# All four cross attentions ahead of the self attentions, small mask products, normalising on GpSimd: a gated attention block with a mixture of experts on eight cores

## The chip, the cores and the metric

One Trainium2 chip, all 8 of its cores. The batch of 32 sequences is split, four sequences to a core, and no core needs another's result. The metric is the device time in microseconds of the slowest core.

## What is computed

Each sequence has 128 tokens of 256 numbers. In the reference (cut to what matters):

```python
# first attention ("A" in the kernel): 16 heads of 16, keys and values from ctx_1024
q = split_heads(layernorm(x) @ Wq.T + bq); k, v = split_heads(ctx @ Wk.T + bk), split_heads(ctx @ Wv.T + bv)
s = where(mask, -1e9, q @ k.T / 4);  a = softmax(s) @ v
x = x + tanh(g_xattn) * (a @ Wo.T + bo)
# second attention ("B"): causal, rotary queries and keys, on y = layernorm(x)
q, k = rope(y) @ Wq.T + bq, rope(y) @ Wk.T + bk;  v = y @ Wv.T + bv
x1 = layernorm(y + softmax(causal(q @ k.T / 4)) @ v @ Wo.T + bo) * w + b
# mixture of 8 experts, the best two of each token
gates = softmax(x1 @ gate_w.T + gate_b); top2 = top_k(gates, 2)
m = sum over top2 of gates * (x1 @ expert_w.T + expert_b)
x = x + tanh(g_ffn) * (layernorm(x1 + m) * w + b)
```

All arithmetic is float32 or, where an operand is split in a high and a low part, three products of the 32-bit reduced type.

## The kernel before, in words

A tile is one sequence: 128 tokens on the 128 partitions, 256 numbers along. A core has tiles 0 to 3. Each tile goes through two attentions, called A and B, and the expert stage. Each engine has its own program, a list of calls written out by hand in an order that the author chose, with semaphores between the engines; the names below are the functions of these lists. Nothing is looped, and each engine takes its list strictly from the top, so what stands behind a waiting call waits too. The order of the attentions is the table PHASES (line 39): A0, A1, A2, B0, A3, B1, B2, B3.

One attention of a tile runs as follows. TensorE makes queries and keys (`A_q`, `A_k` or `B_q`, `B_k`), ScalarE writes their high parts (`queries`, `keys_high`), VectorE the queries' low part and GpSimd the keys' low part (`keys_low`, line 1331, tile k_lo). The score matrix of 16 heads fills four PSUM banks, four heads to a bank. `seed` (line 370) writes the mask into a bank as a product of the identity with the mask, both bfloat16, 128x128 by 128x512; there are four seeds to a tile, and each waits only for the exponentials of its own bank of the attention before. `scores` (line 386) adds the products, 32 rows deep, a strip of rows to a bank. VectorE takes the maxima of a bank (`maxima`), ScalarE the exponentials (`exponentials`, line 693), TensorE transposes the probabilities (`transpose_probs`), ScalarE copies them back (`probs_copy`), TensorE multiplies with the values in strips of 32 columns (`attend`). The sums of the exponentials come from ScalarE for two banks and from GpSimd (`sum_quarters`) for two; `inverse_sums` on VectorE, `inverse_rows` on GpSimd and `inverse_t` on TensorE turn them into a factor that `divide` applies. `project_o` and `finish_a` or `finish_b` end the attention; finish_b(t) writes u_n (line 1000).

Layer norms: VectorE takes the statistics (`stats_x` and so on), GpSimd makes the inverse root (`inverse_root`, two instructions, tile rstd), VectorE applies them: `apply_x` and `apply_y` with one 128x256 instruction (`normalise`, line 889), `apply_u` and `apply_v` with two. After `apply_y`, `rope_even` on VectorE and `rope_odd` and `rope_sum` on GpSimd make the rotary operand.

The expert stage of a tile: `u_t` transposes its input, `gate` makes the logits, `gate_logits` adds their bias, `gate_rank` (line 1019) counts for each expert how many others beat it or equal it with a lower number, with five small VectorE instructions on 128x64, `gate_choice` writes the tile `gates` (line 1045). `transpose_gates` and `bias` on TensorE and eight `expert_sum` on VectorE (line 1051) follow, which take the results of four `expert_pair` (six 512-wide products each, line 293). Four PSUM banks serve all of this; WORK_USES (line 42) says who takes which bank in which order, and `take_work` waits for the one before to be done with it. The weights of the experts are split by ScalarE (`expert_high`) and GpSimd (`expert_low`).

At the start TensorE runs 18 products of ones (`warm_up`, line 304) in three portions, between which it makes A_k(0) and A_x_t(0).

## Time and profile before

| | us |
|---|---|
| median of 3 runs (lowest, highest) | 125.66 (125.19, 125.74) |
| the profiled execution, its own time | 125.32 |
| its span on the slowest core, from first to last instruction | 123.6 |
| spans of the eight cores | 120.8 to 123.6 |
| busy: TensorE, its weight loads | 111.7, 85.3 |
| busy: VectorE, ScalarE, GpSimd | 97.4, 79.0, 75.1 |

Busy time counts instructions of an engine while they run; matmul ends are modelled and overlap. All times below count from the first instruction on the slowest core, core 1. The profile names a tile without its number, and a line is that of the kernel before.

### The profile page before, as it was taken

To read this page: it belongs to the slowest core of one execution; us is meant where nothing else is said; L and a number is where in the kernel's file an instruction comes from. 1 tells how busy PE (TensorE), PEld (TensorE's weight loads), DVE (VectorE), ACT (ScalarE), POOL (GpSimd) and SP (SyncE) were. 2 spreads that over 40 slices of the span, in tenths; PEclk is the share of its full clock that TensorE was granted. 3 is DMA by queue.
4 is the path that set the end of the run, shared out by engine and by line. 5 is a ranking of instruction groups with operands and counts; after the bars stand their busy time and mean duration, and the time that the engine had idled before them with its cause. 6 is when DMAs were issued, how large, how long until landed. Compare 5 with 4: busy or idle time off the path is not lost. (4 is left out here: it accounts for less than half of the span.)

```text
span 123.6 us, 2994 instructions; the slowest of 8 cores (120.8 to 123.6 us)
## 1 busy us (share of the span) xinstructions
PE 111.7 (90%) x990; PEld 85.3 (69%) x990; DVE 97.4 (79%) x254; ACT 79.0 (64%) x295; POOL 75.1 (61%) x137
## 2 busy tenths in 40 slices
PE   7998999999999999999999999299999999989800
PEld 2376986887887879666878887188786867767500
DVE  6426994897869569953898999996999999889962
ACT  2122999999999999899999999157982020100000
POOL 3346779998899998999979978436650040022020
PEclk9999999999999999999999999958999999999996
DMA  3899996699000000000000000000000001000111
GB/s 83 192 279 255 242 219 204 176 257 239 24 0 5 0 0 5 0 3 0 5 0 0 0 5 0 0 5 3 3 0 0 0 0 48 0 0 0 45 42 42
DMA packets 4063, 7.36 MB, mean 60 GB/s; under 512 B 712, under 2 KB 2384, under 8 KB 3792
## 3 DMA queue, kind: packets, MB, share of 16 engines
q1 hardware_dynamic: 3616, 6.97, 21.6%
q10 hardware_dynamic: 432, 0.20, 0.6%
q8 instruction: 8, 0.13, 0.4%
q14 instruction: 7, 0.06, 0.2%
HBM read 6.65 MB, written 0.52 MB: 58 GB/s over the span
## 5 line engine op out<-in xcount | busy, mean ns | idle before, releaser
L702 ACT ACTIVATE probs<-bank,neg_max_A 128x128 f32<-128x128 f32 x64 | 20.3, 428 | 0.5 <-DVE neg_max_A L961 0.5
L702 ACT ACTIVATE probs<-bank,neg_max_B 128x128 f32<-128x128 f32 x64 | 20.5, 434 | 0.0
L712 ACT ACTIVATE probs_t<-bank 128x512 f32<-128x512 f32 x32 | 19.5, 709 | 0.2
L406 PE MATMUL bank<-ident,probs 128*128 128x128 f32 x128 | 18.5, 275 | 0.0
L406 PEld LDWEIGHTS bank<-ident,probs 128*128 128x128 f32 x128 | 14.8, 141 | 3.5 <-issue 1.6
L1255 POOL TENSOR_SCALAR var_eps<-mean_var 128x1 f32<-128x1 f32 x8 | 1.5, 191 | 25.1 <-DVE mean_var L875 25.0
L1051 DVE SCALAR_TENSOR_TENSOR scratch<-bank,gates,scratch 128x256 f32<-128x256 f32 x32 | 15.3, 477 | 1.8 <-PE bank L293 0.4
L293 PE MATMUL bank<-w_experts_hi,u_hi 128*128 128x512 f32 x32 | 13.7, 429 | 0.6 <-DVE scratch L1051 0.5
L1342 POOL TENSOR_TENSOR inv_sums<-probs 128x256 f32<-128x256 f32 x16 | 11.6, 727 | 4.3 <-ACT probs L702 3.6
L293 PE MATMUL bank<-w_experts_hi,u_lo 128*128 128x512 f32 x32 | 12.7, 397 | 0.0
L293 PE MATMUL bank<-w_experts_lo,u_hi 128*128 128x512 f32 x32 | 12.6, 395 | 0.0
L961 DVE TENSOR_REDUCE neg_max_B<-bank 128x4 f32<-128x512 f32 x16 | 10.6, 680 | 2.4 <-PE bank L397 2.4
L961 DVE TENSOR_REDUCE neg_max_A<-bank 128x4 f32<-128x512 f32 x16 | 10.5, 679 | 1.8 <-PE bank L397 1.8
L1296 POOL TENSOR_TENSOR w_experts_lo<-w_experts_f,w_experts_hi 128x512 fp32r<-128x512 f32 x8 | 10.6, 1323 | 1.2 <-ACT w_experts_hi L736 1.2
L1334 POOL TENSOR_TENSOR k_lo<-scratch,k_hi 128x512 fp32r<-128x512 f32 x8 | 10.2, 1279 | 1.5 <-ACT k_hi L691 1.5
L425 PE MATMUL bank<-probs_t,values 128*32 128x128 f32 x256 | 9.7, 278 | 0.0
L702 ACT ACTIVATION_READ_ACCUMULATOR probs<-bank,neg_max_B 128x1 f32 x32 | 9.5, 300 | 0.0
L702 ACT ACTIVATION_READ_ACCUMULATOR probs<-bank,neg_max_A 128x1 f32 x32 | 8.6, 282 | 0.0
L293 PEld LDWEIGHTS bank<-w_experts_hi,u_hi 128*128 128x128 f32 x32 | 6.2, 192 | 3.0 <-issue 1.6
L1344 POOL TENSOR_TENSOR scratch<-inv_sums 128x128 f32<-128x128 f32 x16 | 7.3, 457 | 1.3
L726 ACT ACTIVATE gates_t<-bank 128x128 f32<-128x128 f32 x4 | 1.1, 278 | 10.9 <-PE bank L453 10.9
L956 DVE SCALAR_TENSOR_TENSOR scratch<-bank,cols,head_mask 128x256 f32<-128x256 f32 x16 | 6.9, 471 | 1.3 <-PE bank L286 1.2
(129 smaller groups left out, 287.3 us busy)
## 6 DMA issues: line engine op xcount, KB each, us to landing
w_experts_f<-in_experts SPq DMA_DIRECT2D x2, 1024.0 KB, 8.6
rows_B<-in_rows_B SPq DMA_DIRECT2D x1, 772.0 KB, 11.1
x_in<-in_x SPq DMA_DIRECT2D x4, 128.0 KB, 6.4
out<-x_in SPq DMA_DIRECT2D x4, 128.0 KB, 2.1
ctx_t<-in_ctxT SPq DMA_DIRECT2D x3, 128.0 KB, 6.6
rows_A<-in_rows_A SPq DMA_DIRECT2D x1, 257.0 KB, 7.3
w_Ak<-in_Ak SPq DMA_DIRECT2D x1, 256.0 KB, 4.3
w_Aq<-in_Aq SPq DMA_DIRECT2D x1, 256.0 KB, 5.7
```

The source lines that it names most:

```text
L293: done = pe.matmul(out_ap, l, r, start=n == 0, stop=n == len(terms) - 1)
L406: done = pe.transpose(bank[:, i * P:(i + 1) * P], probs[prob_slot(tag, t)][:, b * GROUP + i, :], ident[:])
L425: done = pe.matmul(bank[strip:strip + STRIP, c * P:(c + 1) * P], values[t][:, head_of(b, i), :], probs_t[prob_slot(tag, t)][:, b * GROUP + ...
L702: done = act.activation(probs[prob_slot(tag, t)][:, n, :], score_banks[b][:, i * P:(i + 1) * P], ACT.Exp, bias=neg_max[tag][t][:, n:n + 1] ...
L712: act.activation(probs_t[prob_slot(tag, t)][:, b * GROUP:(b + 1) * GROUP, :].rearrange("p h q -> p (h q)"), work_bank(f"{tag}_pt{b}", t)[: ...
L956: dve.scalar_tensor_tensor(out=k_heads[t][:, c], in0=strips, scalar=k_col[tag][:, c:c + 1], in1=head_mask[:], op0=ALU.add, op1=ALU.mult).t ...
L961: dve.tensor_reduce(neg_max[tag][t][:, b * GROUP:(b + 1) * GROUP], score_banks[b][:].rearrange("p (h k) -> p h k", k=P), AXIS_X, ALU.max, ...
L1051: dve.scalar_tensor_tensor(out=moe[t][e % 2], in0=work_bank(f"pair{e // 2}", t)[:, (e % 2) * EMBED:(e % 2 + 1) * EMBED], scalar=gates[t][: ...
L1296: pool.tensor_tensor(experts_lo[:, :, cut], experts_f[stage][:, :, at * EMBED:(at + 1) * EMBED], experts_hi[:, :, cut].bitcast(F32), ALU.s ...
L1334: pool.tensor_tensor(k_lo[t][:], k_heads[t], k_hi[t][:].bitcast(F32), ALU.subtract).then_inc(sem[tag + "_kl"], 1)
L1342: pool.tensor_tensor(half_sums[t], exps[:, :, 0:P // 2], exps[:, :, P // 2:P], ALU.add).then_inc(sem[tag + "_half"], 1)
L1344: pool.tensor_tensor(quarter_sums[t][:, b * GROUP:(b + 1) * GROUP, :], half_sums[t][:, :, 0:P // 4], half_sums[t][:, :, P // 4:P // 2], AL ...
```

## The change

The diff has these parts.

1. PHASES puts all A ahead of all B, and every engine's list and WORK_USES are written anew for that.
2. `seed` makes sixteen products of 32 rows by 32 columns, 512 wide, in place of four of 128 by 128. The host lays the mask out four times, turned by 32 rows each time, so that each of the sixteen uses a different piece of the array. All wait for the last exponentials of the attention before. The causal mask comes from the host too, as a fifth mask.
3. `normalise`, for x and y, moves from VectorE to GpSimd. `mask_of_tile` works on 128x512 in place of 128x128, five times.
4. `gate_rank` becomes one GpSimd subtraction (`gate_leads`) and two VectorE instructions.
5. The warm-up products all stand first; the gate memsets come first on GpSimd; u_n shares the memory of `normed`.

```diff
-PHASES = (("A", 0), ("A", 1), ("A", 2), ("B", 0), ("A", 3), ("B", 1), ("B", 2), ("B", 3))
+PHASES = (("A", 0), ("A", 1), ("A", 2), ("A", 3), ("B", 0), ("B", 1), ("B", 2), ("B", 3))
...
-        mask_u8 = sb("mask_u8", [P, tiles, P], mybir.dt.uint8)
-        mask_add = per_tile("mask_add", [P, P], BF16)
+        mask_u8 = sb("mask_u8", [P, tiles + 1, GROUPS, P], mybir.dt.uint8)
+        mask_add = per_tile("mask_add", [P, GROUPS, P], BF16)
...
-        u_n = per_tile("u_n", [P, EMBED])
+        u_n = normed
...
             load_x(2)
+            sp.dma_start(mask_u8[:, 1:], dram["mask"][:, 1:]).then_inc(sem["ld_m1"], 16)
             load_rows(rows_A, "rows_A", "ld_rows_A")
...
-            def seed(tag, t, b):
+            def seed(tag, t):
...
-                    pe.wait_ge(sem[before + "_exp"], GROUPS * tile + b + 1)
+                    pe.wait_ge(sem[before + "_exp"], GROUPS * (tile + 1))
...
-                pe.matmul(score_banks[b][:], ident_bf[:], mask[:].unsqueeze(1).to_broadcast([P, GROUP, P]), start=True,
-                          stop=False, skip_group_check=True)
+                for b in range(GROUPS):
+                    for quarter in range(P // STRIP):
+                        rows = slice((quarter - b) % GROUPS * STRIP, ((quarter - b) % GROUPS + 1) * STRIP)
+                        pe.matmul(score_banks[b][quarter * STRIP:(quarter + 1) * STRIP, :], ident_bf[rows, rows],
+                                  mask[rows, b, :].unsqueeze(1).to_broadcast([STRIP, GROUP, P]), start=True, stop=False,
+                                  tile_position=(rows.start, quarter * STRIP), skip_group_check=True)
...
             warm_up(11)
+            warm_up(4)
+            warm_up(3)
             A_k(0)
-            warm_up(4)
             A_x_t(0)
-            warm_up(3)
             A_q(0)
...
-                other = logits[t][:].unsqueeze(1).to_broadcast([P, EXPERTS, EXPERTS])
-                this = logits[t][:].unsqueeze(2).to_broadcast([P, EXPERTS, EXPERTS])
-                dve.tensor_tensor(beats[t][:], other, this, ALU.is_gt).then_inc(sem["beats"], 1)
-                dve.tensor_tensor(equals[t][:], other, this, ALU.is_equal).then_inc(sem["beats"], 1)
-                dve.wait_ge(sem["beats"], 4 * t + 2)
-                dve.tensor_tensor(equals[t][:], equals[t][:], lower_tri[:], ALU.mult).then_inc(sem["beats"], 1)
-                dve.wait_ge(sem["beats"], 4 * t + 3)
-                dve.tensor_tensor(beats[t][:], beats[t][:], equals[t][:], ALU.add).then_inc(sem["beats"], 1)
-                dve.wait_ge(sem["beats"], 4 * t + 4)
+                dve.wait_ge(sem["leads"], t + 1)
+                dve.tensor_tensor(beats[t][:], leads[t][:], lower_tri[:], ALU.is_gt).then_inc(sem["beats"], 1)
+                dve.wait_ge(sem["beats"], t + 1)
                 dve.tensor_reduce(rank[t][:], beats[t][:], AXIS_X, ALU.add).then_inc(sem["rank"], 1)
...
+            def normalise(n, src, signal, t):
+                pool.wait_ge(sem["rs_" + n], t + 1)
+                pool.tensor_scalar(normed[t][:], src[t][:], mean_var[n][t][:, 0:1], rstd[n][t][:], ALU.subtract,
+                                   ALU.mult).then_inc(sem[signal], 1)
...
+            def gate_leads(t):
...
+                other = logits[t][:].unsqueeze(1).to_broadcast([P, EXPERTS, EXPERTS])
+                this = logits[t][:].unsqueeze(2).to_broadcast([P, EXPERTS, EXPERTS])
+                pool.wait_ge(sem["logits"], 2 * t + 2)
+                pool.tensor_tensor(leads[t][:], other, this, ALU.subtract).then_inc(sem["leads"], 1)
...
             def mask_of_tile(t):
-                pool.wait_ge(sem["ld_m"], 16)
+                pool.wait_ge(sem["ld_m0" if t == 0 else "ld_m1"], 16)
                 pool.tensor_scalar(mask_add[t][:], mask_u8[:, t], MASKED, 1.0, ALU.mult, ALU.mult).then_inc(sem["mask"], 1)
...
+def turned(mask):
...
+    return np.stack([np.roll(mask, -STRIP * b, axis=-2) for b in range(GROUPS)], axis=-2)
```

`lower_tri` now holds minus 2 to the -126 where the other expert has the lower number and 0 elsewhere, so that a lead greater than it counts an equal rival too.

VectorE, before, around the ranking of tile 0 (the number at a name's end is the tile; u_n1 and base1 belong to apply_u(1)):

```order
L945 SCALAR_TENSOR_TENSOR q_lo3<-bank5,cols,q_hi3 128x128 x2
L1025 TENSOR_TENSOR beats0<-logits0 128x64
L1026 TENSOR_TENSOR equals0<-logits0 128x64
L1028 TENSOR_TENSOR equals0<-equals0,lower_tri 128x64
L1030 TENSOR_TENSOR beats0<-beats0,equals0 128x64
L1032 TENSOR_REDUCE rank0<-beats0 128x8
L905 SCALAR_TENSOR_TENSOR base1<-u_n1,mean_var_11,rows_B 128x256
L908 SCALAR_TENSOR_TENSOR base1<-base1,rstd_11,rows_B 128x256
L1037 RECIPROCAL gate_inv0<-gate_sum0 128x1
L1039 SCALAR_TENSOR_TENSOR chosen0<-rank0,gate_exp0 128x8
L1045 TENSOR_SCALAR gates0<-chosen0,gate_inv0 128x8
```

VectorE, changed, the same place:

```order
L987 TENSOR_REDUCE neg_top0<-logits0 128x1
L994 TENSOR_TENSOR beats0<-leads0,lower_tri 128x64
L996 TENSOR_REDUCE rank0<-beats0 128x8
L938 TENSOR_REDUCE sums_B2<-scratch2 128x8
L942 RECIPROCAL inv_heads_B2<-sums_B2 128x16
L875 SCALAR_TENSOR_TENSOR base1<-normed1,mean_var_11,rows_B 128x256
L878 SCALAR_TENSOR_TENSOR base1<-base1,rstd_11,rows_B 128x256
L1001 RECIPROCAL gate_inv0<-gate_sum0 128x1
L1003 SCALAR_TENSOR_TENSOR chosen0<-rank0,gate_exp0 128x8
L1009 TENSOR_SCALAR gates0<-chosen0,gate_inv0 128x8
L931 TENSOR_REDUCE neg_max_B3<-bank0 128x4
```

Two ranking instructions stand in place of five, and inverse_sums(B,2), which was ahead of the ranking, stands behind it, ahead of apply_u(1).

GpSimd, before, ahead of and around the keys of tile 3 (inv_sums2 and scratch2 from probs are the sums of attention B2; k_lo3 the keys of B3):

```order
L1342 TENSOR_TENSOR inv_sums2<-probs0 128x256
L1344 TENSOR_TENSOR scratch2<-inv_sums2 128x128
L1314 TENSOR_TENSOR base3<-normed3,rows_B 128x256
L1342 TENSOR_TENSOR inv_sums2<-probs0 128x256
L1344 TENSOR_TENSOR scratch2<-inv_sums2 128x128
L1255 TENSOR_SCALAR var_eps_11<-mean_var_11 128x1
L1257 TENSOR_TENSOR rstd_11<-var_eps_11,neg_half 128x1
L1350 TENSOR_SCALAR inv_sums2<-inv_heads_B2 128x256
L1334 TENSOR_TENSOR k_lo3<-scratch3,k_hi3 128x512
L1296 TENSOR_TENSOR w_experts_lo<-w_experts_f1,w_experts_hi 128x2x256 x2
```

GpSimd, changed, the same place, with leads0, which the ranking of tile 0 waits for:

```order
L1265 TENSOR_TENSOR w_experts_lo<-w_experts_f0,w_experts_hi 128x2x256 x2
L1315 TENSOR_TENSOR inv_sums2<-probs0 128x256
L1317 TENSOR_TENSOR scratch2<-inv_sums2 128x128
L1307 TENSOR_TENSOR k_lo3<-scratch3,k_hi3 128x512
L1315 TENSOR_TENSOR inv_sums2<-probs0 128x256
L1317 TENSOR_TENSOR scratch2<-inv_sums2 128x128
L1237 TENSOR_TENSOR leads0<-logits0 128x64
L1206 TENSOR_SCALAR var_eps_11<-mean_var_11 128x1
L1208 TENSOR_TENSOR rstd_11<-var_eps_11,neg_half 128x1
L1323 TENSOR_SCALAR inv_sums2<-inv_heads_B2 128x256
```

The keys of tile 3 stand ahead of the second sum of B2 and the leads of tile 0 behind both; base3 is gone from here, and two expert subtractions stand in the place of one.

## Rows read from the trace of the kernel before

**Rows 1.** Busy time of each engine by stretch (start:end, then its length); us.

```profile
12.50:77.40 64.90, 64.10 (x733) 51.57 (x731) 52.01 (x125) 64.03 (x245) 57.53 (x96) 1.00 0.26 65
77.40:84.60 7.20, 4.75 (x20) 3.79 (x17) 6.31 (x15) 2.49 (x9) 3.12 (x4) 0.76 0.01 2
84.60:97.73 13.13, 13.02 (x96) 10.12 (x95) 11.99 (x41) 8.15 (x33) 5.00 (x7) 1.00 0.00 1
97.73:121.45 23.72, 18.50 (x80) 13.53 (x78) 20.76 (x59) 1.34 (x5) 3.70 (x10) 1.00 0.05 18
```

**Rows 2.** Timeline of ScalarE: start us, duration us, engine, line, instruction, output<-inputs, count.

```profile
45.38 0.42 ACT L702 ACTIVATE probs<-bank,neg_max_B 128x128 f32<-128x128 f32 x1
...
72.89 0.80 ACT L686 ACTIVATE q_hi<-bank,cols 128x128 fp32r<-128x128 f32 x2
73.39 0.82 ACT L691 ACTIVATE k_hi<-scratch 128x512 fp32r<-128x512 f32 x1
...
76.89 0.86 ACT L736 ACTIVATE w_experts_hi<-w_experts_f 128x512 fp32r<-128x512 f32 x1
80.25 0.28 ACT L726 ACTIVATE gates_t<-bank 128x128 f32<-128x128 f32 x1 [2.50 <-PE bank L453]
```

**Rows 3.** Timeline of VectorE, 74 to 80 us.

```profile
74.25 0.21 DVE L1025 TENSOR_TENSOR beats<-logits 128x64 f32<-128x64 f32 x1
74.38 1.30 DVE L1026 TENSOR_TENSOR equals<-logits 128x64 f32<-128x64 f32 x1
...
75.97 1.20 DVE L1030 TENSOR_TENSOR beats<-beats,equals 128x64 f32<-128x64 f32 x1
77.20 0.22 DVE L1032 TENSOR_REDUCE rank<-beats 128x8 f32<-128x64 f32 x1
...
77.85 1.52 DVE L908 SCALAR_TENSOR_TENSOR base<-base,rstd,rows_B 128x256 f32<-128x256 f32 x1
...
79.60 0.23 DVE L1045 TENSOR_SCALAR gates<-chosen,gate_inv 128x8 f32<-128x8 f32 x1
```

**Rows 4.** Timeline of GpSimd, the key and expert subtractions.

```profile
34.50 2.51 POOL L1334 TENSOR_TENSOR k_lo<-scratch,k_hi 128x512 fp32r<-128x512 f32 x2
...
74.29 1.31 POOL L1334 TENSOR_TENSOR k_lo<-scratch,k_hi 128x512 fp32r<-128x512 f32 x1 [0.19 <-ACT k_hi L691]
75.78 1.30 POOL L1296 TENSOR_TENSOR w_experts_lo<-w_experts_f,w_experts_hi 128x512 fp32r<-128x512 f32 x1 [0.18 <-ACT w_experts_hi L736]
77.82 1.26 POOL L1296 TENSOR_TENSOR w_experts_lo<-w_experts_f,w_experts_hi 128x512 fp32r<-128x512 f32 x1 [0.74 <-ACT w_experts_hi L736]
```

**Rows 5.** Timeline of TensorE, the start.

```profile
6.62 1.03 PE L307 MATMUL bank<-const-bfloat16-1.0 128*128 128x512 bf16 x4
...
10.70 0.39 PE L397 MATMUL bank<-k_hi,q_hi 32*128 32x256 f32 x4 [0.33 <-DVE q_lo L945]
```

**Rows 6.** Timeline of TensorE, 73 to 80 us.

```profile
73.47 0.81 PE L383 MATMUL bank<-causal_add,ident_bf 128*128 128x512 bf16 x3
...
75.30 0.64 PE L425 MATMUL bank<-probs_t,values 128*32 128x128 f32 x16
...
76.10 0.28 PE L397 MATMUL bank<-k_lo,q_hi 32*128 32x256 f32 x4
...
79.88 0.33 PE L453 MATMUL bank<-ident,gates 128*128 128x128 f32 x1 [2.45 <-DVE gates L1045]
```

**Rows 7.** Groups by form, GpSimd: busy us, mean ns of one, idle before.

```profile
L1359 POOL TENSOR_TENSOR x<-x,rows_B 128x256 f32<-128x256 f32 x4 | 2.9, 729 | 0.0
...
L1350 POOL TENSOR_SCALAR inv_sums<-inv_heads_B 128x256 f32<-128x256 f32 x4 | 1.8, 442 | 2.6 <-DVE inv_heads_B L972 2.4
...
L1301 POOL TENSOR_SCALAR mask_add<-mask_u 128x128 bf16<-128x128 uint8 x4 | 1.2, 298 | 1.3 <-DMA mask_u<-in_mask 1.1
```

**Rows 8.** Timeline of VectorE, 91 to 98 us.

```profile
91.33 1.20 DVE L1028 TENSOR_TENSOR equals<-equals,lower_tri 128x64 f32<-128x64 f32 x1
...
97.31 0.42 DVE L1000 TENSOR_TENSOR u_n<-bank,base 128x256 f32<-128x256 f32 x1
```

More of the change, by code:

```diff
@@ L29 @@
 MASKED = -(2.0 ** 100)
+TINY = 2.0 ** -126
 PROB_SLOTS = 2
@@ L68 @@
+    ("pair1", 2, 3), ("pair2", 2, 2), ("gates_t", 3, 0), ("pair3", 2, 1), ("bias", 3, 3),
+    ("pair0", 3, 2), ("pair1", 3, 0), ("pair2", 3, 1), ("pair3", 3, 3),
 )
@@ L104 @@
     "A_base", "A_res", "B_base", "B_res", "rope_cos", "rope_sin", "roped",
-    "logits", "neg_top", "gate_exp", "beats", "rank", "gate_inv", "chosen", "gates", "gates_t", "moe",
+    "logits", "neg_top", "gate_exp", "leads", "beats", "rank", "gate_inv", "chosen", "gates", "gates_t", "moe",
 )
@@ L1500 @@
     tiles = x.shape[0] // CORES
-    per_core = [dict(arrays, mask=np.ascontiguousarray(mask[c * tiles:(c + 1) * tiles].transpose(1, 0, 2)),
+    causal = table["causal"].astype(mask.dtype)[None]
+    per_core = [dict(arrays, mask=np.ascontiguousarray(turned(np.concatenate([mask[c * tiles:(c + 1) * tiles], causal])).transpose(1, 0, 2, 3)),
                      **{k: np.ascontiguousarray(v[c * tiles:(c + 1) * tiles]) for k, v in split.items()})
```

677 lines of the change are left out of this document (325 added, 352 removed).

## Prediction

> **What bounds the kernel now.** I read the busy time by stretch first, then the timelines of ScalarE, VectorE, GpSimd and TensorE around the gap that it shows, then the costs of single forms. The program has three stretches and a hole [rows 1]. From 12.5 to 77.4 us ScalarE is busy 64.0 of 64.9 us, TensorE 64.1 and GpSimd 57.5. TensorE's busy time is modelled and its instructions overlap, so it says less than ScalarE's: ScalarE's rows start one right after another (the query copies at 72.89, the key copy at 73.39 [rows 2]), so the attention stage is ScalarE's, with GpSimd close behind. From 77.4 to 84.6 nobody is full: ScalarE 2.5 of 7.2 us, TensorE 4.8, mean granted clock 0.76, so part of it ran at 1.2 GHz instead of 2.4. From 84.6 on VectorE and TensorE are full together (VectorE 12.0 of 13.1, then 20.8 of 23.7; in the last stretch VectorE's gaps are mostly the hand-over between dependent instructions).
>
> The hole has a cause that the change touches. TensorE stands 2.45 us in front of the transpose of tile 0's gates and issues it at 79.88 [rows 6]. It waits for `gates`, which VectorE writes at 79.60 [rows 3]. VectorE is late because gate_rank(0) takes from 74.25 to 77.42, with two 64-element instructions of 1.30 and 1.20 us, and then a 128x256 step of apply_u(1) takes 1.52 us. Each of the three ends 0.1 to 0.3 us after a long GpSimd subtraction ends (75.60, 77.08, 79.08) [rows 4], and none ends before; undisturbed the small ones take 0.21 to 0.23 us [rows 3]. ScalarE ends its stock of work at about 77.75 and idles until 80.25 [rows 2]. Behind the hole VectorE has 17.9 us of work to the row that closes the last attention, finish_b(3), ending 97.73, and 23.7 more to the end [rows 8].
>
> **The change, part by part.** The profiled execution took 125.32 us; the median of the runs is 125.66. I work out differences against the trace and take them off the median, 0.3 above it.
>
> *Start.* All 18 warm-up products now stand ahead of A_k(0). The seven moved ones cost 0.26 us each (four in 1.03 [rows 5]), 1.8 in all, but they also stood on the query path before, so A_q(0) ends some 1 us later, and the first scores begin at about 11.8 to 12.1 instead of 10.70 [rows 5]. A_k(1) and the key copy of tile 1 are done in that gap, which gives ScalarE back about 0.5 us (a key copy, 73.39 to 73.91 [rows 2]), and the tanh comes behind the first exponentials: +0.2. The sum is +0.8 us (0.2 to 1.3). The causal mask no longer needs its VectorE cast, and the second mask load of 256 KB stands on SP's queue ahead of rows_A and what follows; their users were moved behind too. Nothing for these.
>
> *Attention stage, ScalarE.* Its instructions are the same in number and shape, only in another order. So 64.9 us stay; its 0.9 us of idle is the most that the reordering could return; I take -0.4.
>
> *Seeds.* Each tile had four products of 128x512; now sixteen of 32 rows by 32 columns, still 512 wide. Three of the old kind take 0.81 us [rows 6], so four cost about 1.0. Packing is seen in this trace: 24 score products of 32 rows run four abreast, about 0.03 us each (a group of four every 0.12), and 16 value products of 32 columns take 0.64 us [rows 6]. Abreast in fours the sixteen cost as much as before, all abreast some 0.4. I take 0.5 a tile, nearest to the packed rows: -4 us of TensorE over eight tiles, worth nothing, because ScalarE covers it. If that cover went, the gain would be up to 4. All four seeds now wait for the last exponentials of the tile before, with the scores queued behind that wait and the transposes ahead of it; ScalarE has five to eight copies in hand at each such place, 3.3 to 3.8 us at 0.26 to 0.5 each, against 2 us for seeds, scores and the first maximum. Nothing.
>
> *Normalising.* Eight instructions of 128x256 leave VectorE and come to GpSimd. The nearest GpSimd form of this shape takes 0.44 us with one input, 0.73 with two [rows 7]; I take 0.5. Mask work there becomes 128x512 five times: a 128x128 one takes 0.30 [rows 7], so between 0.74 (a constant part kept) and 1.2 (in proportion); I take 0.75, as the 128x256 forms take less than twice a 128x128. Up to tile B3's keys GpSimd gains 3.0 (six normalisings) and 2.7 (masks), and is rid of 7.3 (three residuals, one base, one expert subtraction, the gate memsets, and a sum, a root and a row copy that now stand behind the keys). So there it is no later. B0's keys are made at 37.0 [rows 4]. In the new order there stand ahead of them, besides, two row foldings 1.1, an expert subtraction 1.3, tile A3's sums 2.4, a row copy and a root 1.2, four normalisings 2.0, masks 3.0, less two bases and the memsets 2.4: 45.6. They are needed when the exponentials of the fourth place end, 45.7 [rows 2], and the seeds are in. That is no slack to speak of, so I charge +0.5 (0 to 3) for GpSimd's queue: the scores wait behind the keys, ScalarE behind the scores.
>
> *End of the attention stage.* ScalarE ended exponentials B2 at 72.9, where the query copies begin [rows 2]. In the new order queries and keys of tile 3 (0.5 each) and a probability copy (0.5) come ahead of that: 72.9+0.8-0.4+0.5+1.5 = 75.3. Ranking of tile 0 is now one GpSimd subtraction of 128x64 (under the 0.46 of a 128x128; 0.35) and two VectorE instructions, 0.4 instead of 3.17 us. On GpSimd the subtraction stands behind two sums of tile 2 and B3's keys, all due by then. The gates then wait for inverse_sums(B,2), which needs the last exponentials, for apply_u(1), 1.0 us or 2.0 if blocked again, and for the choice: 2.5 to 3.9 us after 75.3. I take 3.2, so 78.5 instead of 79.84: **-1.3**. TensorE, done with its scores at about 76.6, still waits nearly 2 us.
>
> *From there to finish_b(3).* VectorE's 17.9 us lose: add_values(3) 0.33, ranking of tile 1 1.7 of 2.0 (the 1.20 us row [rows 8]), ranking, logits and choice of tile 2, which move behind, 1.9, and gain stats_v(0) 0.6: 14.5. TensorE's 13.0 of the stretch from 84.6 [rows 1], less a pair of tile 1 (six 512-wide products, 1.4), plus bias, transposes, values and a projection that follow the gates (2.8), is 14.4. Since both must mesh I take 15.2 (14.4 to 16.5): **-2.7**.
>
> *Tail.* 23.7 us lose 0.7 (ranking of tile 3) and 0.6 (stats_v(0)) and gain 1.25 for tile 2's logits, ranking and choice; TensorE gains 0.5 for gate(2). I take **+0.3** (-0.3 to +1).
>
> Sum: -1.3 - 2.7 + 0.3 = -3.7 us. 121.6 for a profiled execution, 122.0 against the median.
>
> The Trainium skill speaks against one part: TensorEngine Tiling (Array Packing), Restrictions and Gotchas, says that different row tiles cannot access the same PSUM bank at the same time. The four seeds of a bank come from four row strips. By it the seeds go one after another, and the time is that of the third rival. The trace shows row strips only with a bank each, so no row of it decides this.
>
> **The rivals.**
>
> *GpSimd becomes the bound (slower).* For it: 57.5 of 64.9 us busy, and keys are queued behind everything. At the upper prices, 0.73 and 1.2, four normalisings cost 0.25 more each and three masks 0.45 more: B0's keys are 2.3 us later than counted, B2's (six normalisings) 2.5 to 3; I take 2.5. Each of the seven normalisings in the stage can also be held up by, or hold up, a VectorE row, as VectorE's rows show for the reverse [rows 3, 4]: 7 x 0.4 = 2.8. Together 5.3: 122.0+5.3 = 127.3. It decides from 3.7 us of slip on. Against it: B3's keys were moved ahead of a sum, and masks 0 and 1 fall into GpSimd's idle first stretch.
>
> *The hole stays.* The gates still wait behind the last exponentials and apply_u(1), and TensorE behind the gates. If the wait on `leads` comes to a microsecond and the clock falls again (the stretch at 0.76), the gates come at 80 instead of 78.5, and VectorE meets late pairs, +1: 124.5. For it: 2 us of standing are in my own sum.
>
> *The seeds run one after another (much slower).* One 512-wide product every 0.22 to 0.27 us, 16 a tile, is 3.5 to 4.3: some +2.6 x 8 = 21 us of TensorE, of which its slack takes 7: about 136. For it the fact that the four of a bank share it; against it the two packed kinds [rows 6], which are this in its two halves.
>
> *More is won.* If no hole is left and the GpSimd queue does not slip, -2 more: 120.
>
> **How the numbers follow.** A measurement of this kernel can tell 0.5%, 0.6 us, from no change. Forecast (120.3 to 123.8) 0.50; hole stays 0.18; GpSimd bound 0.17; seeds in sequence 0.05; more won 0.10. The range 119.8 to 126.6 leaves out about 0.06 below and 0.14 above (the seeds and half of the GpSimd case). Faster: 0.50+0.10+0.13 of the hole case = 0.73; within 0.5%: 0.07; slower: 0.20.
>
> **What would show it.** Right: ScalarE busy without a break over 2 us until B3's exponentials; GpSimd's normalising near 0.5 and masks near 0.75; two ranking rows of about 0.2 us; gates of tile 0 at 78 to 79; finish_b(3) at 92.5 to 95; sixteen seeds in 0.4 to 1 us. Wrong: TensorE or ScalarE waiting for k_lo or for `normed` from GpSimd in the middle, seeds of 3 us, a long wait of VectorE on `leads`, or a clock below 1.00 for over 4 us.

## The result and the profile after

The changed kernel takes 127.61 us (median of 4 runs, 127.51 to 128.64), the kernel before 125.70 beside it (125.19 to 127.11). The ratio is 1.021, 95% interval 1.014 to 1.027: slower, by 1.5% in the medians and some 2% in the ratio, where 122.0 was forecast and 126.6 was the top of the range. Some executions show a lower granted clock on the cores of one die and take longer; all ratios, and all medians behind this paragraph, leave them out. The profiled execution has a span of 125.8 us on core 4, against 123.6 before.

Busy time by stretch of the changed kernel: from the first exponentials to the end of those of B's tile 2, from there to the first exponentials of B's tile 3, to the end of finish_b(3), and the tail.

```profile
13.81:81.70 67.89, 61.97 (x742) 49.24 (x742) 47.71 (x114) 61.27 (x239) 62.10 (x95) 0.97 0.21 60
81.70:87.34 5.64, 4.10 (x76) 2.67 (x78) 4.87 (x11) 3.89 (x12) 3.46 (x4) 1.00 0.00 0
87.34:99.61 12.27, 11.69 (x107) 9.44 (x100) 11.73 (x33) 9.02 (x36) 10.60 (x17) 1.00 0.01 3
99.61:125.80 26.19, 19.76 (x86) 14.69 (x84) 21.09 (x63) 1.73 (x7) 4.68 (x12) 0.94 0.06 21
```

The first stretch of [rows 1] runs on past the end of these exponentials, so the kernel before is shown once more, cut as above:

```profile
12.50:72.99 60.49, 59.69 (x660) 48.28 (x659) 47.86 (x116) 59.62 (x234) 54.38 (x93) 1.00 0.28 70
```

The stretch has grown by 7.4 us. ScalarE is busy 61.3 of 67.9 us in it, where it was busy 59.6 of 60.5. GpSimd, the last pair of numbers, behind ScalarE's, is now the fullest engine there: 62.1 of 67.9. GpSimd's forms say why (busy us, mean ns):

```profile
L1212 POOL TENSOR_SCALAR normed<-x_in,mean_var_A,rstd_A 128x256 f32<-128x256 f32 x4 | 4.9, 1224 | 0.3
L1212 POOL TENSOR_SCALAR normed<-x,mean_var_B,rstd_B 128x256 f32<-128x256 f32 x4 | 4.9, 1222 | 0.5
```

Eight of 1.22 us each, 9.8 us in all, where the prediction had 0.5 each. The timeline of the opening on GpSimd, changed kernel, shows three of the long instructions in one row of work without a gap:

```profile
13.46 1.22 POOL L1212 TENSOR_SCALAR normed<-x_in,mean_var_A,rstd_A 128x256 f32<-128x256 f32 x1
14.66 1.27 POOL L1307 TENSOR_TENSOR k_lo<-scratch,k_hi 128x512 fp32r<-128x512 f32 x1
16.01 0.62 POOL L1270 TENSOR_SCALAR mask_add<-mask_u 128x512 bf16<-128x512 uint8 x1
...
17.63 0.62 POOL L1270 TENSOR_SCALAR mask_add<-mask_u 128x512 bf16<-128x512 uint8 x1
18.35 1.22 POOL L1212 TENSOR_SCALAR normed<-x_in,mean_var_A,rstd_A 128x256 f32<-128x256 f32 x1
```

TensorE stands in front of it (timeline of TensorE, then its busy time and granted clock in two stretches of 4 us):

```profile
10.49 0.43 PE L387 MATMUL bank<-mask_add,ident_bf 32*32 32x512 bf16 x16
10.86 1.16 PE L287 MATMUL bank<-ctx_t,w_Ak 128*128 128x128 f32 x8
...
19.63 0.44 PE L299 MATMUL bank<-ident,normed 128*128 128x128 f32 x2 [2.16 <-POOL normed L1212]
```

```profile
16.00:20.00 4.00, 1.60 (x12) 1.34 (x12) 2.93 (x8) 3.56 (x19) 3.64 (x6) 1.00 1.01 227
20.00:24.00 4.00, 4.00 (x53) 3.19 (x51) 0.00 (x0) 2.56 (x6) 3.34 (x8) 0.57 0.96 294
```

TensorE is busy 1.60 of 4 us, and in the four that follow its granted clock is 0.57, most of them at 1.2 GHz instead of 2.4. The exponentials of tile 1 start at 24.92 us, against 21.80 before (timelines of ScalarE, changed and before):

```profile
24.92 2.17 ACT L683 ACTIVATE probs<-bank,neg_max_A 128x128 f32<-128x128 f32 x8 [1.64 <-DVE neg_max_A L931]
```

```profile
21.80 2.55 ACT L702 ACTIVATE probs<-bank,neg_max_A 128x128 f32<-128x128 f32 x9
```

The first row of the timeline of TensorE is the sixteen seeds: the next product starts 0.37 us later (forecast 0.5).

The second loss is at the gates. VectorE, GpSimd and TensorE there:

```profile
82.69 2.67 POOL L1265 TENSOR_TENSOR w_experts_lo<-w_experts_f,w_experts_hi 128x512 fp32r<-128x512 f32 x2
83.19 0.97 DVE L1003 SCALAR_TENSOR_TENSOR chosen<-rank,gate_exp 128x8 f32<-128x8 f32 x1
84.25 1.13 DVE L1009 TENSOR_SCALAR gates<-chosen,gate_inv 128x8 f32<-128x8 f32 x1
85.30 1.27 DVE L931 TENSOR_REDUCE neg_max_B<-bank 128x4 f32<-128x512 f32 x2
85.44 0.33 PE L458 MATMUL bank<-ident,gates 128*128 128x128 f32 x1 [1.54 <-DVE gates L1009]
```

The blocked rows of [rows 3] are gone (the two ranking rows take 0.24 and 0.22 us), but two others of eight elements each are blocked in their place, by the same kind of GpSimd subtraction. The maxima of tile 3 stand behind them, though their scores have ended at 83.9.

The row that ends finish_b(3) is this one:

```profile
99.19 0.42 DVE L970 TENSOR_TENSOR normed<-bank,base 128x256 f32<-128x256 f32 x1
```

From these rows the whole difference can be put together. The transpose of tile 0's gates comes at 85.44 instead of 79.88 [rows 6]: +5.56. From there to the end of finish_b(3) it is 14.17 us instead of 17.85 [rows 6, 8]: -3.68. From there to the end of the span it is 26.19 instead of 25.87: +0.32. The sum is +2.2, which is the difference of the spans.

### The profile page after: what moved, and what is told of

It is laid out like the page before. It is cut to its first block and busy times, and to the rows that moved or that the text cites. A ratio compares the mean times of both kernels' runs of the same rounds, so it can differ in the third digit from the quotient of the medians.

```text
span 125.8 us, 3162 instructions; the slowest of 8 cores (124.5 to 125.8 us)
## 1 busy us (share of the span) xinstructions
PE 110.0 (87%) x1086; PEld 83.2 (66%) x1086; DVE 91.5 (73%) x233; ACT 79.4 (63%) x295; POOL 88.1 (70%) x148
## 5 line engine op out<-in xcount | busy, mean ns | idle before, releaser
L693 ACT ACTIVATE probs_t<-bank 128x512 f32<-128x512 f32 x32 | 20.6, 676 | 2.2 <-PE bank L411 2.2
L411 PE MATMUL bank<-ident,probs 128*128 128x128 f32 x128 | 19.1, 283 | 0.9 <-DVE normed L970 0.4
L411 PEld LDWEIGHTS bank<-ident,probs 128*128 128x128 f32 x128 | 15.2, 145 | 3.6 <-issue 1.5
L683 ACT ACTIVATION_READ_ACCUMULATOR probs<-bank,neg_max_A 128x1 f32 x32 | 9.4, 295 | 0.0
L430 PEld LDWEIGHTS bank<-probs_t,values 128*32 128x32 f32 x256 | 6.0, 109 | 3.2 <-issue 2.7
L672 ACT ACTIVATE k_hi<-scratch 128x512 fp32r<-128x512 f32 x8 | 5.4, 678 | 3.7 <-DVE scratch L926 3.7
## 6 DMA issues: line engine op xcount, KB each, us to landing
w_experts_f<-in_experts SPq DMA_DIRECT2D x2, 1024.0 KB, 15.2
```

What stands on the lines that cost most here:

```text
L411: done = pe.transpose(bank[:, i * P:(i + 1) * P], probs[prob_slot(tag, t)][:, b * GROUP + i, :], ident[:])
L430: done = pe.matmul(bank[strip:strip + STRIP, c * P:(c + 1) * P], values[t][:, head_of(b, i), :], probs_t[prob_slot(tag, t)][:, b * GROUP + ...
L683: done = act.activation(probs[prob_slot(tag, t)][:, n, :], score_banks[b][:, i * P:(i + 1) * P], ACT.Exp, bias=neg_max[tag][t][:, n:n + 1] ...
L693: act.activation(probs_t[prob_slot(tag, t)][:, b * GROUP:(b + 1) * GROUP, :].rearrange("p h q -> p (h q)"), work_bank(f"{tag}_pt{b}", t)[: ...
```

## The experiments

All times are medians; the kernel before was at 125.2 to 125.9 beside each group, and the ratio to it is given with its 95% interval. "Gates" is the start of that transpose of tile 0's gates in the run's profile.

**1. Is it the normalising?** First all eight back on VectorE in the changed order, `apply_y(t)` right ahead of `rope_even(t)`:

```diff
+            apply_y(0)
             rope_even(0)
```

> The changed kernel with its eight x and y normalisings (128x256) back on VectorE, nothing else moved. Theory 1 (the 1.22 us that one takes on GpSimd, 9.8 us in all in a queue without gaps from 26 to 82 us, delays keys, rotary operands and transposes): 4 to 7 us below the changed kernel's 127.6, so 121 to 124, and below the kernel before. Theory 2 (the loss is the new order: seeds that wait for all exponentials of the attention before, all products of ones first, masks ahead of apply_x(2)): within 1 us of 127.6.

131.44 us, ratio 1.047 (1.043 to 1.051). A miss. The waits of GpSimd (total us, times, longest):

```profile
POOL scratch L1304 <- DVE normed L872: 7.1, 3, 4.7
```

`rope_odd` stands at the head of GpSimd's queue and waits for the late `normed`, and everything behind it waits too. I had placed the calls badly, so this run says nothing of the theory. Next, normalising left on GpSimd with constants in place of the mean and the scale, so that it is cheap and in the same place:

```diff
-                pool.tensor_scalar(normed[t][:], src[t][:], mean_var[n][t][:, 0:1], rstd[n][t][:], ALU.subtract, ALU.mult)
+                pool.tensor_scalar(normed[t][:], src[t][:], 1.0, 1.0, ALU.mult, ALU.mult)
```

> The changed kernel with the x and y normalisings still on GpSimd but multiplying by the constant 1 twice in place of subtracting the mean and multiplying by the inverse root; so mean and scale are left out. It should take the 0.40 to 0.47 us of the one-scalar 128x256 forms instead of 1.22. This is the changed kernel at the price that the prediction gave the instruction. Theory 1: 3.5 to 6 us below 127.6, so 121.6 to 124. Theory 2: within 1 us of 127.6.

122.82 us, ratio 0.978 (0.974 to 0.981); each takes 0.40 us, and the gates come at 79.18 (the prediction had 78.5). And the reverse, the kernel before with only the normalising moved, behind each `inverse_root`:

```diff
             inverse_root("A", 0)
+            apply_x(0)
```

> The kernel before with only this part of the change: apply_x and apply_y on GpSimd, each behind its inverse root. Theory 1: slower than before by 4 us or more (128 to 133), as 6 to 7 of the eight at 1.22 us fall into GpSimd's stretch that is 89% busy. Theory 2: within 1 us of the kernel before.

132.59 us, ratio 1.056 (1.052 to 1.061). So this part alone costs 7 us in the old order.

**2. The ranking alone**, in the old order (leads on GpSimd behind the roots):

```diff
-                dve.tensor_tensor(beats[t][:], other, this, ALU.is_gt).then_inc(sem["beats"], 1)
...
+                dve.wait_ge(sem["leads"], t + 1)
+                dve.tensor_tensor(beats[t][:], leads[t][:], lower_tri[:], ALU.is_gt).then_inc(sem["beats"], 1)
```

> The kernel before with only the shorter ranking (one GpSimd subtraction, two VectorE instructions). The ranking took 3.17, 2.0, 1.04 and 1.04 us on VectorE. If the hole at 77.4 to 84.6 us was the ranking's doing: 2 to 4 us faster than before (121.7 to 123.7). If apply_u(1) or the last exponentials hold the gates as well: under 1 us.

120.47 us, ratio 0.958 (0.954 to 0.962), more than I expected: the ranking rows take 0.21 and 0.22 us, `chosen` 0.14, and TensorE waits 0.43 us for the gates instead of 2.45 [rows 6]:

```profile
78.72 0.33 PE L454 MATMUL bank<-ident,gates 128*128 128x128 f32 x1 [0.43 <-DVE gates L1040]
```

This is the fastest kernel of the study. The same edit backwards in the changed order:

```diff
-            gate_leads(0)
```

> Changed kernel with the old five-instruction ranking on VectorE, and no leads on GpSimd. In the old order the shorter ranking was worth 5.1 us. Theory 1 (the changed order has taken the ranking off the path at the hole, since gates have more time; what is left is VectorE's time in the tail): 129 to 131 us. Rival A (its worth is the same in either order): 132.5 us or more. Rival B (leads on the full GpSimd queue cost what the ranking gives): within 0.7 us of 127.6.

129.42 us, ratio 1.032 (1.029 to 1.034): 1.8 us for the ranking here, within theory 1, near its lower edge. In this order none of its five rows is blocked (0.22 us each), and the gates come at 85.50, as without it (85.44).

**3. Normalising on VectorE again, early this time**, `apply_y(t)` one instruction behind its statistics:

```diff
             stats_y(0)
             maxima("A", 2, 3)
+            apply_y(0)
```

> Changed kernel with all eight normalisings back on VectorE, and this time early: each second one right behind the instruction after its statistics, so that no GpSimd rotation waits for it, as three did for up to 4.7 us in the run before with normalising on VectorE. Theory 1 (the eight times 1.22 us in GpSimd's full queue are what costs): 121 to 125 us, GpSimd busy about 78 us, normed rows on VectorE about 0.3 to 0.5 us, the opening stall (1.60 us of TensorE in 16 to 20 us) filled. Rival A (the new order is slow for other reasons, and the run before was not just badly placed): 127 us or more, with ScalarE waiting for TensorE or VectorE in the same places. If theory 1 holds only in part, because VectorE is given 8 instructions that it shares its time with, 125 to 127.

129.44 us, ratio 1.032 (1.028 to 1.036), a time of rival A. Theory 1 in its simple form falls: GpSimd is busy 78.1 us and the kernel is still slow. The timeline of VectorE:

```profile
45.72 1.35 DVE L872 TENSOR_SCALAR normed<-x,mean_var_B,rstd_B 128x256 f32<-128x256 f32 x1 [1.60 <-POOL rstd_B L1227]
```

VectorE now waits 1.60 us for the root, which stands deep in GpSimd's queue, and then takes 1.35 us for a row that takes 0.41 elsewhere. The maxima and values behind it are late, and TensorE waits 2.06 us for them at 48.14. The list of GpSimd was written for roots that are followed by their use on the same engine; both tries inherit that. What the changed order would do with its roots placed for VectorE was not tried, and stays open.

**4. The opening stall alone:** on GpSimd the root and the normalising of tile 2 ahead of keys and masks.

```diff
+            inverse_root("A", 2)
+            apply_x(2)
             keys_low("A", 1)
             mask_of_tile(1)
-            inverse_root("A", 2)
             mask_of_tile(2)
-            apply_x(2)
```

> Changed kernel in which GpSimd takes the root and the normalising of tile 2 ahead of the keys of tile 1 and the masks of tiles 1 and 2, and nothing else is moved. Theory 1 (part of the 7 us lies in the opening, where TensorE waits 2.16 us for the normalising of tile 2 and the clock falls after it): the transpose of tile 2 comes about 2 us earlier, exponentials of tile 1 start at 22.5 to 23.5 instead of 24.92, and the whole takes 125.5 to 126.5 us. Rival A (GpSimd's sum of work binds, not one wait): the masks or keys of tile 1 are late instead, or the queue without gaps from 26 us ends at the same time, and the whole stays within 0.6 us of 127.6.

130.47 us, ratio 1.039 (1.035 to 1.044). The stall at 19.63 goes (TensorE is busy 3.23 us of 16 to 20), and a longer one stands 11 us later:

```profile
30.76 0.69 PE L299 MATMUL bank<-ident,inv_sums 128*128 128x128 f32 x2 [2.95 <-POOL inv_sums L1323]
```

The gates come at 87.07. So the stall was not the term that binds: another wait took its place. But rival A, by which GpSimd's sum of work decides and nothing changes, does not fit either, since that sum is the same (busy 88.2 us against 88.1) and the time is 2.9 us longer. The order within the queue counts as well as its length.

**5. Where of the eight?** Only A's four with constants:

```diff
+                by = (1.0, 1.0, ALU.mult) if n == "A" else (mean_var[n][t][:, 0:1], rstd[n][t][:], ALU.subtract)
+                pool.tensor_scalar(normed[t][:], src[t][:], *by, ALU.mult).then_inc(sem[signal], 1)
```

> Changed kernel in which only the four normalisings of A use constants in place of mean and scale (so A's queries are not normalised); the four of B stay whole. All eight with constants gave 4.8 us back. Theory 1a (the loss by normalising lies in the opening, where TensorE waits 2.16 us and runs 20 to 24 us at a granted clock of 0.57): A's half gives 3 to 4 us, 123.6 to 124.6 us. Theory 1b (each normalising costs its share of a full queue wherever it stands): half, 2.0 to 2.8 us, 124.8 to 125.6. Rival (the loss sits in B's stage, from 40 us on): 126.5 to 127.6.

124.75 us, ratio 0.993 (0.990 to 0.996): 2.9 us of the 4.8, on the border between theory 1a (from 3) and 1b (to 2.8), so it does not tell them apart. A's four, all in the first 26 us, carry somewhat more than half; the rest lies with B's four.

**6. What makes it dear?** First in two steps, subtract with the mean, then scale:

```diff
-                pool.tensor_scalar(normed[t][:], src[t][:], mean_var[n][t][:, 0:1], rstd[n][t][:], ALU.subtract, ALU.mult)
+                pool.tensor_scalar(normed[t][:], src[t][:], mean_var[n][t][:, 0:1], 1.0, ALU.subtract, ALU.mult)
+                pool.wait_ge(sem["centred_" + n], t + 1)
+                pool.tensor_scalar(normed[t][:], normed[t][:], rstd[n][t][:], 1.0, ALU.mult, ALU.mult)
```

> Changed kernel in which each normalising on GpSimd is two instructions with one value per partition each (subtract the mean, then scale) instead of one with two. If each takes 0.44 to 0.47 us, as the scaling of rows_A does, a normalising takes 0.9 to 1.0 us with the wait between, 0.25 less than 1.22, and GpSimd is busy about 2 us less. Theory 1 (the whole goes by GpSimd's time: 6.7 us less of it gave 4.8 us back): 126.0 to 126.6 us. Rival A (each of the two is 0.6 us or more, so that it costs what one did): 127.6 or more. Rival B (which wait ends last is chance, and small steps give nothing): within 0.5 us of 127.6.

132.43 us, ratio 1.053 (1.049 to 1.057). The time is one that rival A allows, 127.6 or more, but not by two equal steps. GpSimd's groups:

```profile
L1212 POOL TENSOR_SCALAR normed<-x_in,mean_var_A 128x256 f32<-128x256 f32 x4 | 4.6, 1149 | 0.3
...
L1215 POOL TENSOR_SCALAR normed<-normed,rstd_A 128x256 f32<-128x256 f32 x4 | 1.9, 480 | 0.4
```

The subtraction alone costs nearly what both did. So ten forms were measured at the end of the changed kernel, behind the last output:

```diff
             inverse_root("2", 3)
+            pool.wait_ge(sem["out"], tiles)
+            for a, b, op0, op1 in forms:
+                pool.tensor_scalar(normed[1][:], normed[2][:], a, b, op0, op1).then_inc(sem["forms"], 1)
```

> Changed kernel with twenty tensor_scalar instructions on GpSimd after the last output, 128x256 f32, in ten forms, each twice: which two operations, and whether each takes an immediate or one value per partition. Splitting the normalising in two gave 1.15 us for subtract-then-scale with one value per partition, and 0.48 us for the scaling alone. Theory 3 (what is dear on GpSimd is a form with subtract or add in it, or one with two different operations): all forms with subtract take 1.1 to 1.2 us, all of multiply, multiply 0.40 to 0.48. Rival A (the subtract alone is dear): the forms with add take under 0.6 us, and a normalising with the negated mean would cost about half. Rival B (the per-partition mean is dear, read out of its pair of values): multiply by it is dear too.

One execution took 142.74 us with the twenty. The timeline of GpSimd, first pass:

```profile
123.48 1.23 POOL L1445 TENSOR_SCALAR normed<-normed,mean_var_A,rstd_A 128x256 f32<-128x256 f32 x1 [1.15 <-DVE x_in L890]
124.81 1.14 POOL L1445 TENSOR_SCALAR normed<-normed,mean_var_A 128x256 f32<-128x256 f32 x1
126.04 1.07 POOL L1445 TENSOR_SCALAR normed<-normed 128x256 f32<-128x256 f32 x1
127.21 0.56 POOL L1445 TENSOR_SCALAR normed<-normed,mean_var_A,rstd_A 128x256 f32<-128x256 f32 x1
127.87 0.47 POOL L1445 TENSOR_SCALAR normed<-normed,mean_var_A 128x256 f32<-128x256 f32 x1
128.44 0.48 POOL L1445 TENSOR_SCALAR normed<-normed,rstd_A 128x256 f32<-128x256 f32 x1
129.02 1.21 POOL L1445 TENSOR_SCALAR normed<-normed,rstd_A,mean_var_A 128x256 f32<-128x256 f32 x2
130.32 0.41 POOL L1445 TENSOR_SCALAR normed<-normed 128x256 f32<-128x256 f32 x1
130.82 1.23 POOL L1445 TENSOR_SCALAR normed<-normed,rstd_A,mean_var_A 128x256 f32<-128x256 f32 x1
```

The first three are subtract then multiply: two values per partition, one, none. Then come add, multiply with two values; add, multiply with one; multiply twice with one; multiply, multiply and multiply, add with two each (1.21 us together); multiply, add with none; multiply, subtract with two. The second pass of the ten gives the same times to 0.02 us. It is rival A: every form with a subtract costs 1.07 to 1.23 us, every other one 0.41 to 0.6, whatever its operands. The Trainium skill, GPSIMD Engine Reference, Engine selection, says of elementwise add, multiply and max that work with one input runs on GpSimd at roughly line rate. The forms of add and multiply bear this out roughly: 0.41 to 0.6 us, where VectorE's own normalising of this shape took 0.44 for A in the kernel before. The price of a subtract is told by the rows above alone.

So the changed kernel with an add of the negated mean, which VectorE makes with a one-column instruction of 0.15 us:

```diff
+                    dve.tensor_scalar(neg_mean[n][t][:], mean_var[n][t][:, 0:1], -1.0, None, ALU.mult)
...
-                pool.tensor_scalar(normed[t][:], src[t][:], mean_var[n][t][:, 0:1], rstd[n][t][:], ALU.subtract, ALU.mult)
+                pool.tensor_scalar(normed[t][:], src[t][:], neg_mean[n][t][:], rstd[n][t][:], ALU.add, ALU.mult)
```

> Changed kernel, normalising still on GpSimd and whole, but as add of the negated mean instead of subtract of the mean; VectorE negates the mean in a one-column instruction behind each statistics. The twenty forms measured on GpSimd gave 1.23 us for subtract and 0.56 for add with the same two values per partition. Theory 1 with this price (GpSimd's time is what the changed kernel lost; eight times 0.67 us less on GpSimd, and all eight with constants gave 4.8 us back): normalising rows 0.56 us, 123.0 to 124.2 us, GpSimd busy 82.8 us. Rival (the extra step of VectorE and the handshake behind it take the gain): 125.5 or more.

124.67 us, ratio 0.989 (0.983 to 0.995). The rows take 0.56 us and GpSimd is busy 83.0 us, both as expected; the time is 0.5 us above the range. This run is the changed kernel near the price that the prediction gave, so its first stretch and its keys of B0 can be held against the forecast. First the stretch and the keys of this run, then the keys of the changed kernel:

```profile
13.96:77.23 63.27, 59.74 (x741) 48.05 (x742) 47.73 (x120) 61.06 (x239) 57.39 (x94) 1.00 0.23 63
45.34 1.28 POOL L1313 TENSOR_TENSOR k_lo<-scratch,k_hi 128x512 fp32r<-128x512 f32 x1
```

```profile
49.08 1.28 POOL L1307 TENSOR_TENSOR k_lo<-scratch,k_hi 128x512 fp32r<-128x512 f32 x1
```

The stretch falls from 67.9 to 63.3 us, and B0's keys are done at 46.6 instead of 50.4. Four kernels now differ in little but this one step: GpSimd busy 81.4, 83.0, 88.1 and 91.2 us, time 122.8, 124.7, 127.6 and 132.4. From end to end that is 9.6 us of time for 9.8 us of GpSimd, though not evenly (1.9 us for the first 1.6, 2.9 for the next 5.1, 4.8 for the last 3.1).

**7. The gates.** Changed kernel, their exponential ahead of B2's last exponentials on ScalarE, and on VectorE:

```diff
+            gate_choice(0)
             inverse_sums("B", 2)
             apply_u(1)
-            gate_choice(0)
```

> Changed kernel in which only the gates of tile 0 come earlier: their exponential ahead of the last exponentials of B's tile 2 on ScalarE, and the choice ahead of the sums and of the second half of tile 1's normalising on VectorE. In the changed kernel the choice and the gates took 0.97 and 1.13 us at 83.19 to 85.3, while GpSimd ran two expert subtractions, and TensorE waited 1.5 us. Theory 1 (this second half of the loss is VectorE blocked by GpSimd's long subtractions, and the step can be moved out of their way): the two rows take 0.2 us each, TensorE does not wait for the gates, and the whole takes 125.5 to 126.5 us. Rival A (something else is then blocked in their place, as the maxima or tile 1's base): within 0.6 us of 127.6.

126.37 us, ratio 1.005 (1.003 to 1.007), 1.2 us less and within theory 1. VectorE's rows, out of the way of the subtractions:

```profile
81.26 0.17 DVE L1003 SCALAR_TENSOR_TENSOR chosen<-rank,gate_exp 128x8 f32<-128x8 f32 x1
81.52 0.23 DVE L1009 TENSOR_SCALAR gates<-chosen,gate_inv 128x8 f32<-128x8 f32 x1
```

TensorE no longer waits for them; the gates go at 84.19 and finish_b(3) ends at 98.38 instead of 99.61. With the add form too:

> The same with the gates of tile 0 early as well, which gave 1.3 us by itself. If the two losses lie at different places, they add: 121.7 to 123.0 us, which would be the prediction's 122.0. Rival (the queue is then bound by the same wait in both, and they overlap): within 0.4 us of the version with add alone.

122.26 us, ratio 0.971 (0.966 to 0.977). Together 5.3 us, where the two by themselves gave 2.9 and 1.2: they more than add.

**8. The small seeds in the old order**, with the shorter ranking, four of 32x32 to a bank where each full product stood:

```diff
-                pe.matmul(score_banks[b][:], ident_bf[:], mask[:].unsqueeze(1).to_broadcast([P, GROUP, P]), start=True,
...
+                for quarter in range(P // STRIP):
...
```

> Kernel before with the shorter ranking and with the small mask seeds too (four 32-row products in each bank where the one full product stood, masks in the new layout, order and normalising as before). Theory 1 (the TensorE time that seeds give back lies under ScalarE until 75 us and is worth nothing): within 1% of the kernel with the ranking alone, 119.5 to 121.5 us. Rival A (TensorE's time counts, since it is 90% busy): faster by 2 to 3 us, 117.5 to 118.5. Rival B (row strips of one bank run in sequence): each group of four takes as long as the one did or longer, 121 us or more.

122.2 us, ratio 0.974 (0.969 to 0.978), 1.7 us above the ranking alone. With the masks' load behind that of rows_A:

```diff
-            sp.dma_start(mask_u8[:, 1:], dram["mask"][:, 1:]).then_inc(sem["ld_m1"], 16)
             load_rows(rows_A, "rows_A", "ld_rows_A")
+            sp.dma_start(mask_u8[:, 1:], dram["mask"][:, 1:]).then_inc(sem["ld_m1"], 16)
```

> The kernel before with the shorter ranking and small seeds again, with one line moved: the masks of tiles 1 to 3 are loaded behind the rows of A instead of ahead of them. In the run before, ScalarE waited 4.35 us for those rows (until 13.92) and its first exponentials began at 14.03 us against 13.37 with the ranking alone. Theory 1 (the 2 us that this version lost came from that load; the seeds themselves are worth nothing): first exponentials at 12.5 to 13.4, 120.0 to 121.0 us, the same as the ranking alone within 0.5%. Rival A (seeds cost, by the four wider masks on GpSimd): still 121.5 to 122.5. Rival B (TensorE's time counts after all): under 119.5.

122.2 us, ratio 0.972 (0.969 to 0.976). The first exponentials are back at 13.39 us and nothing is won: the load was not the cause. Timelines of TensorE, the small seeds here, then the full one in the kernel with the ranking alone:

```profile
28.53 0.39 PE L386 MATMUL bank<-mask_add,ident_bf 32*32 32x512 bf16 x4
28.85 0.66 PE L410 MATMUL bank<-ident,probs 128*128 128x128 f32 x4
```

```profile
27.28 0.38 PE L384 MATMUL bank<-mask_add,ident_bf 128*128 128x512 bf16 x1
27.49 0.60 PE L407 MATMUL bank<-ident,probs 128*128 128x128 f32 x4
```

Four small ones between other products take 0.32 us, the one full product 0.21. Sixteen in one piece:

```diff
             transpose_probs("A", 0, 0)
-            seed("A", 1, 1)
...
+            seed("A", 1, 0)
+            seed("A", 1, 1)
+            seed("A", 1, 2)
+            seed("A", 1, 3)
             scores("A", 1, 0)
```

> Order before with the shorter ranking and small seeds, the sixteen of a tile now in one piece right ahead of its scores, instead of four pieces between other products. In the run before, a piece of four (one bank) took 0.32 us from its start to the next product (28.53 to 28.85) where the full product takes 0.22 (27.28 to 27.49 with the ranking alone), while the changed kernel's sixteen in one piece take 0.37 for all four banks. Theory 2 (small seeds pay only in one piece; split they cost 32 times 0.1 us more of TensorE, and that time counted for 1.9 us): TensorE's seeds take 0.4 us a tile, and the whole is 119.0 to 121.0 us, at or under the ranking alone (120.5). Rival A (the small seeds cost by their masks on GpSimd, 0.62 us each and one more): 121.5 to 122.5 as before. Rival B (in one piece they wait for the last exponentials of the tile before and hold the scores back): 121 or more, with TensorE waiting for ScalarE ahead of the seeds.

122.37 us, ratio 0.976 (0.973 to 0.978). TensorE is busy 106.2 us instead of 109.2, and the time stays. Last, the wide masks with full products:

```diff
-                for quarter in range(P // STRIP):
...
+                pe.matmul(score_banks[b][:], ident_bf[:], mask[:, 0, :].unsqueeze(1).to_broadcast([P, GROUP, P]), start=True,
+                          stop=False, skip_group_check=True)
```

> Order before with the shorter ranking, the masks converted and loaded in the four-times-wide layout of the change, but the seeds as before, one full product a bank. Gathering the small seeds took 3 us of TensorE's time away and changed nothing (122.4 against 122.3). Theory 2b (the 1.9 us are the wide masks: 0.62 instead of 0.30 us each on GpSimd and one more, in a queue that has no gaps from 14 us on, and 0.28 MB more to load): 122.0 to 122.8 us. Rival (the small products themselves cost, by another way than TensorE's busy time): 120.3 to 121.0, like the ranking alone.

121.64 us, ratio 0.966 (0.960 to 0.973), between the two. So of the 1.7 us between 120.5 and 122.2 somewhat more than half goes with the wide masks (conversion on GpSimd, 0.62 us each, and their load) and the rest with the small products. The intervals overlap, so the split is rough, and by what way the products cost is not shown, since 3 us less of TensorE's busy time gave nothing back.

## Why the prediction was wrong

**The term that failed is the price of normalising.** The prediction took 0.5 us, nearest to a GpSimd row with one input, with an upper end of 0.73 [rows 7]. It costs 1.22, outside both ends, because the rows were chosen by shape and number of inputs, and no `tensor_scalar` among them had a subtract in it. At 0.56 us, about the forecast price, the kernel takes 124.7 instead of 127.6. B0's keys, forecast for 45.6 us, were done at 50.4; at 0.56 us they are done at 46.6.

**The charge of 0.5 us for GpSimd's queue was too small.** The stretch from the first exponentials to the end of those of B's tile 2 was forecast as 62.0 us and took 67.9. These 5.9 us are most of the 6.9 by which the gates missed 78.5. The rest is 0.5 us at the start (first exponentials at 13.81, not 13.3) and 0.5 behind the exponentials. At 0.56 us for a normalising the stretch takes 63.3 us, so 4.6 of the 5.9 are the price and 1.3 are missing from the queue's charge even at the right price.

**Exponentials to gates.** Forecast 3.2 us in 2.5 to 3.9, measured 3.74, so within its bounds. But the mechanism was only half seen: "2.0 if blocked again" was said of apply_u(1), and it was the choice and the gates that were blocked, in an order that stood in the rows ahead of the prediction. That is the second loss, 1.2 us by itself and 2.4 with the add form, and it is the rival "the hole stays" in part: TensorE waits 1.54 us for the gates, but VectorE waited only 0.28 us for `leads`, and the granted clock stayed 1.00 in that stretch. The Trainium skill, SBUF — State Buffer, Who interferes with whom, says that a VectorE instruction with two inputs in SBUF contends with a GpSimd instruction that reads SBUF, and one with at most one such input and no two-port mode does not. `chosen` has two and took 0.97 us instead of 0.17, while maxima, out of PSUM, took 0.68 at 87.57 beside two subtractions that ran from 87.00 on: the trace agrees.

```profile
87.57 0.68 DVE L931 TENSOR_REDUCE neg_max_B<-bank 128x4 f32<-128x512 f32 x1
87.00 2.53 POOL L1265 TENSOR_TENSOR w_experts_lo<-w_experts_f,w_experts_hi 128x512 fp32r<-128x512 f32 x2 [1.64 <-ACT w_experts_hi L717]
```

**Which case came.** The rival "GpSimd becomes the bound" gave 127.3 at a chance of 0.17; it was 127.6. Its mechanism, work added to GpSimd's queue, is right, but that the two numbers are so near is luck: it had 2.5 us from prices of at most 0.73 and 2.8 from blocked rows, and the runs have 2.9 from the price of 1.22 against 0.56 and, on top of that, 2.4 from the late gates, which it did not count. Nor had it the opening, where TensorE waited 2.16 us for `normed`; 2.9 of the 4.8 us given back by constants came from A's four.

**What held.** The first scores came at 11.95 (forecast 11.8 to 12.1). Sixteen seeds took 0.37 us from their start to the next product (forecast 0.5), and TensorE's time was worth nothing: 3 us of it taken away in the old order (experiment 8) changed nothing. The rival "seeds in sequence" is refuted. If the row strips of a bank took turns, its four products would take four times the 0.21 us of one, some 0.84; all sixteen took 0.37. So the rule that the prediction takes from the Trainium skill, TensorEngine Tiling (Array Packing), Restrictions and Gotchas, does not hold for these products, which write to different partitions of the bank. Masks took 0.62 us (0.75). From the gates to finish_b(3) it was 14.2 us (15.2 forecast, 17.85 before), and the tail +0.3, as forecast. The ranking alone, which the prediction never priced by itself, is worth 5.1 us in the old order and 1.8 in the new.

**Where the expected gain went.** With the cheap form and the early gates the changed order takes 122.3 us. That is near the forecast of 122.0, but partly by luck, as the early gates were no part of the change. The old order with the same ranking and the same seeds takes 122.2 to 122.4 as well, with normalising on VectorE, and with the ranking alone 120.5. So the new order, the move to GpSimd and the small seeds together win nothing in these runs; the shorter ranking is the only part that was seen to gain. The new order was not run by itself. Why it fares so badly with normalising on VectorE was shown only to the first late root; the rest is open.

## What to carry to other kernels

When work moves to an engine that runs a strict queue and is busy 57.5 of 64.9 us, measure the exact instruction, operation included, before pricing it by shape: a factor of two in one form made 2.9 of the 5.6 us between forecast and result. Split a change into its parts and run each alone; here one of them was worth more than the whole. And when a wait is taken away in a full queue, look for the next wait on the same engine, since moving one root and its normalising forward took a wait of 2.16 us away, brought one of 2.95, and cost 3 us in all.

## What the runs showed of the hardware

- GpSimd's tensor_scalar on 128x256 float32 takes 1.07 to 1.23 us with a subtract in either place and 0.41 to 0.6 us with add and multiply. Values per partition cost about 0.08 us each. A `tensor_tensor` subtraction shows no such price: 1.27 us for 128x512, where an addition of 128x256 takes 0.73.
- Four 32x32 seeds placed between 128x128 products take 0.32 us, more than one 128x128 product of the same width (0.21), while sixteen in one piece take 0.37. The Trainium skill, TensorEngine Tiling (Array Packing), Key Properties, says that changing the tiling mode drains TensorE; the 0.11 us by which the four exceed the one would fit that, but no run here separates it from other causes.
- Two VectorE instructions of eight elements a partition took 0.97 and 1.13 us beside GpSimd subtractions, and 0.17 and 0.23 without them.
